# A transformer block on one core: zeroing of the sorted rows moved into the attention's steps, third scatters ten returns in, more pieces scaled on ScalarE

## The diff under test

- The three tables of sorted rows become one, and its zeros are stored in 13 equal parts by the DMA queue of SyncE, one in each of the attention's steps 0 to 12, in place of five stores by ScalarE's queue at step 13. Destination offsets of the scatters now hold the chunk's start.
- GpSimd issues 15 (first attention) or 25 (second) of the first chunk's scatters behind the last attention step's own four, before 10 or 20.
- In the expert layer the routing of the third chunk ends at step 42 (before: 48), and its scatters begin after 10 returns (before: 24), still alternating with returns.
- Piece 2 is fetched at step 137 and added over steps 141 to 148, piece 3 is fetched at step 138. Of pieces 3 to 7 ScalarE multiplies both shares by their gates, and VectorE adds each share in one 128x1024 operation; before, VectorE did pieces 2 to 7 in 128x128 operations, but for the second share of pieces 6 and 7.

```diff
--- before.py
+++ after.py
@@ -63,8 +63,10 @@
 SCATTER_SLOT = 12
 ROW_COLS = ALL_TILES * ROW_WORDS
 LOADS = 4
-ZERO_ROWS = 3
-ZERO_STORES = sum(1 + (n % ZERO_ROWS > 0) for n in SLOT_TILES)
+ZERO_STORES = BATCH - 3
+ZERO_WORDS = SLOT_START[-1] * ROW_WORDS // ZERO_STORES
+ZERO_RUN = ZERO_WORDS // 5
+assert ZERO_STORES * ZERO_WORDS == SLOT_START[-1] * ROW_WORDS and 5 * ZERO_RUN == ZERO_WORDS
 ONES_WORD = float(np.array([0x3F803F80], np.uint32).view(np.float32)[0])
 V_COLS = HEAD_DIM + 1
@@ -472,6 +474,10 @@
                         wait_apart(sp, stack_loaded[0], st.at(lambda s: 16 * per_half * (s + 2)), passed)
                     if on("front"):
                         wait_apart(sp, strip_loaded, st.at(lambda s: 16 * per_strip * (s + 3)), passed)
+                    if st.reg is not None or st.first == 0:
+                        if st.reg is None:
+                            sp.wait_ge(tables.marked, 4)
+                        router.clear_sorted(sp, st.at(lambda s: s * ZERO_WORDS))
                 if load:
                     load.on_sync(sp, range(1))
@@ -736,8 +742,6 @@
                         act.wait_ge(filled, 6)
                         if load:
                             norm.on_scalar(act, 1)
-                    if s == BATCH - 3:
-                        router.clear_sorted(act)
                 if biased:
                     bias.load(act)
@@ -846,7 +850,7 @@
                     if load and s == -1:
                         tables.on_gpsimd(pool)
                     if s == BATCH - 1:
-                        router.begin_scatter(pool, 10 if biased else 20)
+                        router.begin_scatter(pool, 15 if biased else 25)
                 if load:
                     load.on_gpsimd(pool)
@@ -1176,7 +1180,7 @@
         self.first_wins = sb("first_wins", [P, EXPERTS])
         self.lower = sb("lower", [P, EXPERTS, EXPERTS])
         self.tile_starts = sb("tile_starts", [P, EXPERTS, max(CHUNK_TILES)])
-        self.zeros = sb("zeros", [P, ZERO_ROWS * ROW_WORDS])
+        self.zeros = sb("zeros", [P, ZERO_RUN])
         self.places_int = None
         self.places = sb("places", [P, SLOT_START[-1] + 2 * ALL_TILES])
         self.spare_rows = self.places[:, 0:SLOT_START[-1]]
@@ -1322,18 +1326,13 @@
         size = CHUNK_TILES[c] * EXPERTS
         return self.temps[:, i * size:(i + 1) * size].rearrange("p (t e) -> p t e", e=EXPERTS)
-    def clear_sorted(self, eng):
-
-        eng.wait_ge(self.tables.marked, 4)
+    def clear_sorted(self, sp, first):
+
+        rows = self.xs_dram.rearrange("(p s) e -> p (s e)", p=P)
+        part = rows[:, first:first + ZERO_WORDS] if isinstance(first, int) else rows[:, bass.ds(first, ZERO_WORDS)]
+        runs = part.rearrange("p (n e) -> p n e", e=ZERO_RUN)
         zeros = self.tables.zeros[:].rearrange("p (o e) -> p o e", o=1)
-        for dram in self.xs_dram:
-            rows = dram.rearrange("(p s) e -> p (s e)", p=P)
-            size = ZERO_ROWS * ROW_WORDS
-            whole = rows.shape[1] // size * size
-            runs = rows[:, 0:whole].rearrange("p (n e) -> p n e", e=size)
-            eng.dma_start(runs, zeros.broadcast_to(list(runs.shape))).then_inc(self.zeros_stored, 16)
-            if whole < rows.shape[1]:
-                eng.dma_start(rows[:, whole:], zeros[:, 0, 0:rows.shape[1] - whole]).then_inc(self.zeros_stored, 16)
+        sp.dma_start(runs, zeros.broadcast_to([P, ZERO_WORDS // ZERO_RUN, ZERO_RUN])).then_inc(self.zeros_stored, 16)
     def mark_rows(self, dve, lo, hi):
@@ -1466,7 +1465,7 @@
                 link(nc.vector.reduce_sum(self.slot_f[:, i, span], key, AX.X))
             for i in range(2):
                 last = nc.vector.tensor_scalar(self.slot_of[:, i, span], self.slot_f[:, i, span], float(ROW_WORDS),
-                                               float(1 - i), ALU.mult, ALU.add)
+                                               float(ROW_WORDS * P * SLOT_START[c] + 1 - i), ALU.mult, ALU.add)
             last.then_inc(self.routed, 1)
             dve.wait_ge(self.routed, c + 1)
@@ -1476,7 +1475,7 @@
             t, i = CHUNK_START[c] + n // 2, n % 2
             part = slice(1, ROW_WORDS) if i == 0 else slice(0, ROW_WORDS - 1)
             self.nc.gpsimd.indirect_dma_start(
-                out=self.xs_dram[c].rearrange("s (e o) -> (s e) o", o=1), in_=self.rows[:, t, part], in_offset=None,
+                out=self.xs_dram.rearrange("s (e o) -> (s e) o", o=1), in_=self.rows[:, t, part], in_offset=None,
                 out_offset=bass.IndirectOffsetOnAxis(ap=self.slot_of[:, i, t:t + 1], axis=0)).then_inc(self.scattered[c], 16)
     def begin_scatter(self, pool, count):
@@ -1558,7 +1557,7 @@
         relu_done = sem("relu_done")
         down_full = sem("down_full")
         ys_ready = sem("ys_ready")
-        second_scaled = sem("second_scaled")
+        scaled = sem("scaled")
         combined = sem("combined")
         out_stored = sem("out_stored")
@@ -1574,12 +1573,14 @@
         NORMALISE_STEPS = {0: 12, 1: 13, 4: 14, 7: 15}
         TURN_STEPS = {3: 12, 6: 13, 9: 14, 12: 15}
         GATE_STEPS = {5: 12, 8: 13, 11: 14, 14: 15}
-        ROUTE_STEPS = {18: 0, 21: 1, 24: 2, 29: 3, 36: 4, 44: 5, 48: 6}
-        FIND_STEP, EXP_STEP, COUNT_STEP = 53, 19, 33
-        FETCH_STEPS = {88: 0, 90: 1}
+        ROUTE_STEPS = {18: 0, 20: 1, 23: 2, 27: 3, 33: 4, 39: 5, 42: 6}
+        FIND_STEP, EXP_STEP, COUNT_STEP = 47, 19, 31
+        FETCH_STEPS = {88: 0, 90: 1, 137: 2, 138: 3}
         COMBINE_STEP = 96
-        BACK_FIRST = 24
-        LAST_PIECES = CHUNK_START[2] // PIECE
+        BACK_FIRST = 10
+        LATE_STEP, LATE_PIECE = 141, CHUNK_START[1] // PIECE
+        LAST_PIECES = LATE_PIECE + 1
+        assert total - LATE_STEP >= PIECE
         PIECES = ALL_TILES // PIECE
         def piece_chunk(j):
@@ -1605,11 +1606,11 @@
             def _(sp):
                 def load(n):
                     c, buffer = chunk_of(n), n % XS_RING
-                    tiles = router.xs_dram[c].rearrange("(s p) e -> s p e", p=P)
+                    tiles = router.xs_dram.rearrange("(s p) e -> s p e", p=P)
                     if n == SLOT_START[c]:
                         sp.wait_ge(scattered[c], 16 * 2 * CHUNK_TILES[c])
                     wait(sp, ys_ready, n - XS_RING + 1)
-                    sp.dma_start(xs[:, buffer, :], tiles[n - SLOT_START[c]]).then_inc(xs_loaded[buffer], 16)
+                    sp.dma_start(xs[:, buffer, :], tiles[n]).then_inc(xs_loaded[buffer], 16)
                 def fetch(j):
@@ -1753,10 +1754,11 @@
                 tile_steps(step)
                 for j in range(LAST_PIECES, PIECES):
                     act.wait_ge(pieces_loaded[j % 4], 16 * 2 * (j // 4 + 1))
-                    for t in range(PIECE):
-                        share, n = returned_rows[:, j % 4, t, EMBD:2 * EMBD], j * PIECE + t
-                        last = nc.scalar.activation(share, share, ACT.Copy, scale=gates[:, 1, n:n + 1])
-                    last.then_inc(second_scaled, 1)
+                    for i in range(2):
+                        for t in range(PIECE):
+                            share, n = returned_rows[:, j % 4, t, i * EMBD:(i + 1) * EMBD], j * PIECE + t
+                            last = nc.scalar.activation(share, share, ACT.Copy, scale=gates[:, i, n:n + 1])
+                        last.then_inc(scaled, 1)
             @block.vector
             def _(dve):
@@ -1819,22 +1821,20 @@
                 def combine(j):
                     rows = range(j * PIECE, (j + 1) * PIECE)
-                    dve.wait_ge(pieces_loaded[j % 4], 16 * 2 * (j // 4 + 1))
-                    scaled = j >= LAST_PIECES
-                    for i in range(1 if scaled else 2):
-                        for t, n in enumerate(rows):
-                            last = nc.vector.scalar_tensor_tensor(
-                                x_sb[:, n, :], returned_rows[:, j % 4, t, i * EMBD:(i + 1) * EMBD],
-                                gates[:, i, n:n + 1], x_sb[:, n, :], ALU.mult, ALU.add)
+                    x_rows = x_sb[:, j * PIECE:(j + 1) * PIECE, :]
+                    for i in range(2):
+                        dve.wait_ge(scaled, 2 * (j - LAST_PIECES) + i + 1)
+                        last = nc.vector.tensor_tensor(x_rows, x_rows, returned_rows[:, j % 4, :, i * EMBD:(i + 1) * EMBD],
+                                                       ALU.add)
                         if i == 0:
                             link(last)
-                    if scaled:
-                        dve.wait_ge(second_scaled, j - LAST_PIECES + 1)
-                        x_rows = x_sb[:, j * PIECE:(j + 1) * PIECE, :]
-                        last = nc.vector.tensor_tensor(x_rows, x_rows, returned_rows[:, j % 4, :, EMBD:2 * EMBD], ALU.add)
                     last.then_inc(combined, 1)
+                    dve.wait_ge(combined, j + 1)
+                    all_stats(rows)
+
+                def all_stats(rows):
+
                     if out_dram is None:
```

(9 more changed lines are left out.)

## What the kernel has to compute

```python
x = x + attn_a(layernorm(x)); x = x + ffn(layernorm(x))
x = x + attn_b(layernorm(x)); x = x + ffn(layernorm(x))

def ffn(x):
    probs = softmax(x @ gate_w.T)
    topk_probs, topk_idx = top_k(probs, 2)
    hidden = relu(einsum('th,ehf->tef', x, w1) + b1)
    all_out = einsum('tef,efh->teh', hidden, w2) + b2
    return sum(take_along_axis(all_out, topk_idx) * topk_probs)
```

## Where the time went without the edit

| what | us |
|---|---|
| median of 3 runs (lowest to highest) | 2740.92 (2738.73 to 2741.37) |
| the profiled execution, its own time | 2747.53 |
| its span | 2745.7 |
| TensorE, VectorE, ScalarE, GpSimd busy | 2257.6, 1978.8, 1731.0, 1428.6 |
| mean granted clock | 0.922 |
| 2560 to 2590: result tiles (L1796) written, granted clock | 13 in 30 us, 0.97 |
| 2590 to 2602: the same | 1 in 12 us, 0.50 |
| 2602 to 2720: the same | 56 in 118 us, 0.98 |
| 2540 to 2560: the same | 10 in 20 us, 1.00 |

### One profiled run, no edit

The page is one execution under the profiler, slowest core; times in us unless marked ns, Lnnn a source line. Parts: engine busy times, 40 slices in busy tenths (PEclk is TensorE's granted clock), DMA queues, the critical chain, the costliest instruction groups (busy, mean ns, idle before and its releaser), DMA issues. The chain is left out here.

```text
span 2745.7 us, 50221 instructions
## 1 busy us (share of the span) xinstructions
PE 2257.6 (82%) x14901; PEld 1094.9 (40%) x14901; DVE 1978.8 (72%) x3585; ACT 1731.0 (63%) x3956; POOL 1428.6 (52%) x1577
## 2 busy tenths in 40 slices
PE   2799999899996867897915999999999968589895
PEld 1222222222221337897911222222222213489895
DVE  7778778777875766665676788888888856566476
ACT  1477777777774734564612788888878857256564
POOL 3577777777774567777732221212212201577775
PEclk9799999999998978998955999999999989799997
DMA  5443343334437132233334354343443471333326
GB/s 148 114 113 100 81 130 101 93 89 131 102 83 217 45 92 77 78 84 101 97 86 127 83 140 104 95 130 98 117 118 89 133 192 27 121 77 82 106 79 197
DMA packets 326653, 293.54 MB, mean 107 GB/s; under 512 B 43872, under 2 KB 309432, under 8 KB 326488
## 3 DMA queue, kind: packets, MB, share of 16 engines
q1 hardware_dynamic: 289784, 231.07, 32.9%
q0 software_dynamic: 17728, 36.47, 3.9%
q10 hardware_dynamic: 18992, 24.16, 3.1%
HBM read 153.50 MB, written 136.18 MB: 106 GB/s over the span
## 5 line engine op out<-in xcount | busy, mean ns | idle before, releaser
L934 DVE TENSOR_REDUCE aa_row_max<-aa_a_ps 128x2 f32<-128x1024 f32 x512 | 602.0, 1219 | 208.2 <-PE aa_a_ps L597 200.6
L934 DVE TENSOR_REDUCE ab_row_max<-ab_a_ps 128x2 f32<-128x1024 f32 x512 | 601.7, 1219 | 180.2 <-PE ab_a_ps L597 174.7
L724 ACT ACTIVATE wide_space<-aa_b_ps 128x512 f32<-128x512 f32 x1024 | 575.2, 599 | 241.7 <-PE aa_b_ps L615 214.5
L724 ACT ACTIVATE wide_space<-ab_b_ps 128x512 f32<-128x512 f32 x1024 | 575.1, 599 | 187.5 <-PE ab_b_ps L615 161.2
L1747 ACT ACTIVATE f_hiddenT<-f_up_ps,wide_space 128x128 f32<-128x128 f32 x1192 | 339.9, 368 | 254.1 <-PE f_down_ps L1714 241.7
L825 POOL TENSOR_TENSOR wide_space<-wide_space,aa_band 128x576 f32<-128x576 f32 x256 | 359.7, 1405 | 215.4 <-ACT wide_space L724 215.2
L615 PE MATMUL aa_b_ps<-aa_q_stack,aa_k_stack 99*128 99x512 bf16 x1024 | 371.3, 397 | 77.8 <-ACT wide_space L724 53.0
L615 PE MATMUL ab_b_ps<-ab_q_stack,ab_k_stack 99*128 99x512 bf16 x1024 | 367.3, 393 | 71.8 <-ACT wide_space L724 50.4
L1664 POOL DMA_INDIRECT results_dram<-f_ys,f_return_to x298 | 327.7, 1100 | 90.8 <-issue 60.7
L1704 PE MATMUL f_up_ps<-f_xsT,wide_space 128*128 128x128 f32 x2384 | 330.4, 283 | 35.1 <-DVE wide_space L1787 32.3
L1478 POOL DMA_INDIRECT sorted_dram<-rows_space,rt_slot_of x256 | 270.7, 1057 | 125.3 <-issue 76.3
(11 more groups left out here) (268 smaller groups left out, 2650.7 us busy)
## 6 DMA issues: line engine op xcount, KB each, us to landing
f_xs<-sorted_dram SPq DMA_DIRECT2D x298, 65.0 KB, 1.9
aa_q_parts_dram<-rows_space SPq DMA_DIRECT2D x48, 384.0 KB
aa_k_stack<-aa_k_parts_dram SPq DMA_DIRECT2D x96, 192.0 KB
aa_q_stack<-aa_q_parts_dram SPq DMA_DIRECT2D x96, 192.0 KB
ab_q_parts_dram<-rows_space SPq DMA_DIRECT2D x48, 384.0 KB, 6.7
ab_k_stack<-ab_k_parts_dram SPq DMA_DIRECT2D x96, 192.0 KB
ab_q_stack<-ab_q_parts_dram SPq DMA_DIRECT2D x96, 192.0 KB
rows_space<-results_dram SPq DMA_DIRECT2D x32, 512.0 KB, 6.6
```

Source lines behind the costliest of these rows:

```text
L724: nc.scalar.activation(probs[:, slot % (2 * GROUP), c, :], b_ps[:, c % 2, :], ACT.Exp).then_inc(exp_done, 1)
L934: nc.vector.reduce_max(by_head[:, GROUP * g + 2 * i:GROUP * g + 2 * i + 2, c], a_ps[:, 2 * i:2 * i + 2, :], AX.X).then_inc(max_taken, 1)
```

## Measured

About level: a run takes 0.45% more time than it did.

The changed kernel takes 2752.6 us (median of 8 runs, 2746.9 to 2758.2) against 2741.5 us before in the same runs: ratio 1.0045, 95% interval 1.0032 to 1.0057, so it is slower by 0.45%. 2708 us were forecast, with a range of 2690 to 2726.

The account below looks back on a forecast made before the run. Attention was taken as paced, without slack, by ScalarE's exponentials and the matmuls around them. The terms -42.5 - 3 + 2 + 6 + 10 - 12 + 6 = -33.5 gave 2708 us, range 2690 to 2726.

Parts of the forecast that it names:

- rival for a slower result: Whole kernel: about 2750 us if zero stores delay stack loads 2 us a step and ring stalls pass 20; slower, chance 0.03.
- the stalls at the ring of result tiles: Expert layers: tile 78 waits for a late return; over 20 us a layer in the slower case.
- Zeros off ScalarE's queue: Both attentions: ScalarE's stops of 22.0 and 20.5 us while issuing zeros go, -42.5; the stores themselves cost +2.
- the clock: Attention: the lowered clock behind ScalarE's zero stops goes too, about -3 us.
- Five more scatters ahead of the second expert layer: End of second attention: five more GpSimd scatters at 1.26 us push the expert layer back by 6.3 us.
- The middle of the expert layers: TensorE's stop for the fetch at step 88 is exchanged for an earlier ring stall at tile 78: +5 a layer, +10.
- Behind the first expert layer: After its steps: with ScalarE scaling 16 shares, the last addition and statistics end about 28 us in, not 38.9: -12.
- What the piece added within the steps costs: Expert layers: adding piece 2 within the steps costs about 3 us a layer, +6.

## Afterwards

### Why the prediction was wrong

**The main cause.** 2708 us were forecast and 2752.6 measured. The change moved the loop of ScalarE's attention code, without touching a line of it. 60 instructions more ahead of it (64 scalings more in the first expert layer, four instructions fewer in the first attention) put the second attention's loop at a place in the stream from which instructions were loaded again in every pass: between 1700 and 2100 us there were 19 instruction loads where the kernel before had none. Each of the five times that ScalarE branched back to the loop's start it stood twice, for 3.4 to 6.1 us, directly behind the branch and again nine instructions later, with no wait that the profile shows, and within each of these ten stops an instruction load began. The same changed kernel with 58 idle instructions in front of the loop took 2707.1 us in place of 2752.6, its second attention 922.6 us in place of 968.9, and with that it was faster than the kernel before (ratio 0.9881). The kernel before, with 60 idle instructions there and no other difference, took 2787.9 us in place of 2741.1. The ten stops add up to 46.7 us on ScalarE. From the loop's first branch to its last, five passes, the changed kernel took 553.4 us, with 58 idle instructions ahead of the loop 503.9 and the kernel before 503.3. The idle instructions cost some 5 us themselves, for the loop came to its first branch 235.4 us into the stage in place of 230.1.

**The failed step.** The prediction took the attention to be free of stops once the zeros were off ScalarE's queue, and counted from the rows of the kernel before only what the new instructions do. It had no term for where the old ones come to lie. Its rival for a slower result, stores of zeros that hold up the stack loads, was not what happened either: with the zeros moved alone, 13 stores of 745 KB in each attention's steps, the kernel took 2696.3 us, and the stalls at the ring of result tiles, which it put at over 20 us a layer, were 10.5 and 7.5 us. That its figure of about 2750 us lies near the measured time is chance.

**The rest of the sum.** With the loop at a good place the changed kernel took 2707.1 us, near the 2708 forecast. That is luck in part: about 5 us of it are the idle instructions, and some of its terms had other sizes and other reasons than the forecast gave.

**Zeros off ScalarE's queue, forecast -42.5, -3 for the clock and +2.** Right in mechanism and size. That part alone took 44.8 us off the median, and both stops were gone.

**Five more scatters ahead of the second expert layer, forecast +6.3.** Right in mechanism and too large. With 25 scatters behind the last step and no stops GpSimd's last scatter ended 6.2 us behind VectorE, with 20 it ended 0.6 us behind it. But from the last branch of ScalarE's loop to the start of the layer it was 183.4 us in place of 180.8: +2.6. They bought nothing in return. The second chunk's first scatter, which waits for its routing, came 21.0 us after the start of the second expert layer both before and after the change; GpSimd only waited for it longer, 16.1 us in place of 9.4.

**The middle of the expert layers, forecast +5 a layer.** Close in size, and in part wrong in reason. The forecast took TensorE's stop at tile 94, where it waits for the third chunk's rows, to be exchanged for an earlier one at tile 78, where the result must wait for a buffer of the ring. That exchange came as forecast: the stops of 13.6 and 13.1 us went, and 10.5 and 7.5 us came. But in the second layer it is not what sets the end. There GpSimd's row of scatters and returns does: in the kernel before it has 339.9 us from the second chunk's first scatter to the last return in which it never stands for more than 0.4 us at a time. With 10 returns ahead of the third scatters it stands 7.8 us for the third chunk's routing, which ends 129 us into the layer, close to the 131 us of the forecast, and the row takes 350.9 us. With 24 returns ahead of them again, everything else as in the changed kernel with its loop at a good place, TensorE stands 13.6 us at tile 94 and the second layer takes 387.5 us in place of 398.0. The first layer gains nothing by it, 391.8 us in place of 391.5: GpSimd's wait of 6.9 us is gone, but with TensorE's stop of 15.0 us the last tile comes 5.3 us later, and the last returns wait for tiles. The kernel takes 15.1 us less (12.8 us less in a second pair of kernels, with the loop at another place), of which the expert layers account for about 10 us in the traces; where the rest comes from is open.

**Behind the first expert layer, forecast -12.** The stage as a whole gave 12.0 us. VectorE's work behind the last tile shrank by 6.2 us (38.9 to 32.7), half of the term, since ScalarE's last two pieces wait for a fetch that waits for GpSimd's last return. Counted along GpSimd, the 12.0 us are three parts: the second chunk's first scatter came 21.1 us into the layer in place of 25.1, with 15 scatters issued ahead of the layer in place of 10 (-4.0); the row from there to the last return took 348.0 us in place of 341.7 (+6.3); and from the last return's issue to the next stage it was 23.5 us in place of 37.9 (-14.4). What the piece added within the steps costs, forecast +3 a layer, was not separated. In the second layer, from the last return to the end, it is 26.2 us before and 25.8 after: nothing, as forecast.

**What is shown and what is not.** That the place of the loop decides is shown by three kernels with it moved by idle instructions alone: the kernel before with 60 of them (two stops a pass), the changed kernel with 100 (one stop a pass, 2738.4 us) and with 58 (none). Why a place is bad is not tested, but the traces suggest it. A load is 8192 bytes, 128 instructions. By the compiled count and in pieces of 128, loops of 312 that started 14, 20 or 24 into a piece were not loaded again, those at 56 and 84 were, each time with about five loads a pass. With the loop at 84 the second stop stood in front of the tenth instruction behind the branch, in all ten passes of two kernels. If a piece ends there, the running stream lies some 35 instructions further on than the compiled count has it. Then the loops from 14, 20 and 24 end at 361, 367 and 371 of 384 and lie in three pieces, and those from 56 and 84 end at 403 and 431 and reach into a fourth; and the loop from 56 has 37 instructions ahead of its first boundary in place of 9, time for the next load, so that its second stop is missing. All eight kernels agree with that. The shift of 35 is an estimate from the place of the second stop, and no run was made to test it.

The Trainium skill says in "Runtime: NRT & Kernel Launch", section "Instruction fetch mechanics", that a taken branch to a target outside the pages that are held forces a load before execution can go on. The stops directly behind the five taken branches, and the 19 loads where there were none, agree with that; the page has the block as 16 KiB, while the loads on this queue are 8.2 KB (0.82 MB in 100 loads over the span), and the measurement decides. By blocks of 16 KiB, which are 256 instructions, a loop from 2104 would start 56 into a block and end at 368 of 512 (with the shift, 403), and it was loaded again all the same.

### What to carry to other kernels

When a kernel has a hardware loop of some hundred instructions on an engine that paces it, any edit ahead of that loop on the same engine can change its time, and by more than the edit is worth: here 47 us from 60 idle instructions. Read the instruction loads in the DMA view of a stretch inside the loop; if there are any, shift the loop with idle instructions before judging the edit, and count what these cost themselves, here some 5 us for 58. Before pricing stops of one engine, look for an engine that never stands, and look in each stage anew: in the second expert layer a stop of 13 us of TensorE was free and some 8 us of GpSimd were paid in full, while in the first, where the tiles and the returns end together, removing 7 us of GpSimd's waits for a stop of TensorE gained nothing. Work moved ahead of a stage pays only if what follows does not wait for something else: ahead of the second layer five scatters issued early cost 2.6 us and moved nothing forward.

### What the runs showed of the hardware

- An engine that runs out of instructions shows in the waits as idle time that ended with "issue", 2.5 to 6.1 us each here, and the queue marked "instruction" has loads of 8.2 KB, one of which began 1.7 to 3.1 us before the end of each of the 25 stops looked at. In loops at a good place that queue has none from 1700 to 2100 us.
- These loads were somewhat cheaper without the stores of zeros among them: ten stops of up to 5.1 us, 36.5 in all, and 40.5 us lost in five passes (543.8 against 503.3), against ten of up to 6.1 us, 46.7 in all, and 49.5 us lost with them (553.4 against 503.9).
- In loops at a bad place the instruction behind the taken branch came 2.9 to 5.8 us after it, in loops at a good place 0.2 to 0.3 us.
- At a second bad place, with the same number of loads, there was one stop a pass in place of two (five, 20.1 us in all). So the number of loads doesn't tell the price. Five passes took 527.9 us there.
- ScalarE's queue took 17.1 us to issue one store of 4485 KB (16.3 us in the second attention), and ScalarE did nothing in that time; a store of 745 KB took SyncE's queue 0.42 us to issue and landed in 6.0 us.
